# A graph convolution that gathers each edge tile once and sums spans of 16 nodes from spread harmonics

**Trace summary.** The page is one execution under the profiler, slowest core; times in us unless marked ns, Lnnn a source line. Parts: engine busy times, 40 slices in busy tenths (PEclk is TensorE's granted clock), DMA queues, the critical chain, the costliest instruction groups (busy, mean ns, idle before and its releaser), DMA issues. The chain is left out here.

```text
span 4389.7 us, 61670 instructions
## 1 busy us (share of the span) xinstructions
PE 3054.0 (70%) x12623; PEld 1670.4 (38%) x12624; DVE 2211.4 (50%) x5706; ACT 808.7 (18%) x2034; POOL 2620.6 (60%) x2752
## 2 busy tenths in 40 slices
PE   1067777588867878887888869998555556655557
PEld 0022222255523333333333326665444444444444
DVE  7799999766655566655555551222222222222221
ACT  2011111167721111111111110000111111111111
POOL 0066767666237677767767757630576777776661
PEclk9599999899989889988888879998555555555555
DMA  7010110011000000000000001100222221122331
GB/s 272 0 32 23 23 23 22 22 24 23 7 13 16 16 16 16 16 16 16 16 16 16 16 14 24 24 10 0 39 37 36 37 37 38 38 35 36 36 36 12
DMA packets 280900, 126.09 MB, mean 29 GB/s; under 512 B 210638, under 2 KB 264398, under 8 KB 278606
## 3 DMA queue, kind: packets, MB, share of 16 engines
q0 software_dynamic: 80800, 56.75, 8.1%
q1 hardware_dynamic: 200078, 69.07, 6.8%
HBM read 82.08 MB, written 42.31 MB: 28 GB/s over the span
## 5 line engine op out<-in xcount | busy, mean ns | idle before, releaser
L891 POOL DMA_INDIRECT conv_feat<-features,conv_src x861 | 939.3, 1091 | 388.0 <-issue 246.7
L936 PE MATMUL conv_ps_agg<-room 128*128 128x512 f32 x1722 | 963.6, 687 | 254.5 <-PEq L75 244.9
L1299 POOL DMA_INDIRECT edge_half<-half_rows,edge_idx x880 | 846.6, 962 | 364.3 <-issue 260.0
L919 DVE TENSOR_TENSOR room<-conv_feat,conv_sh 128x512 f32<-128x512 f32 x861 | 597.7, 694 | 411.3 <-DVEq L75 312.2
L936 PEld LDWEIGHTS conv_ps_agg<-room 128*128 128x128 f32 x1722 | 331.9, 215 | 867.6 <-issue 860.4
L538 PE MATMUL adja_ps<-adja_hot_key,adja_hot_low 128*128 128x512 bf16 x2000 | 455.0, 351 | 284.7 <-PEq L75 257.6
L1378 PE MATMUL edge_ps_s<-edge_hid,edge_hot 128*128 128x64 f32 x1760 | 415.3, 418 | 263.3 <-PEq L75 263.3
L1378 PEld LDWEIGHTS edge_ps_s<-edge_hid,edge_hot 128*128 128x128 f32 x1760 | 406.1, 330 | 358.7 <-issue 343.3
L484 POOL DMA_INDIRECT sorted_edges<-adja_pay,adja_place x416 | 418.3, 1006 | 185.5 <-issue 97.6
L528 DVE TENSOR_SCALAR adja_hot_key<-room 128x800 bf16<-128x800 int16 x1000 | 496.3, 496 | 0.0
L1334 DVE TENSOR_TENSOR edge_pre<-edge_ps_h,edge_half 128x256 f32<-128x256 f32 x220 | 93.3, 424 | 746.1 <-DMA edge_half<-half_rows,edge_idx 635.8
(11 more groups left out here) (281 smaller groups left out, 2849.2 us busy)
## 6 DMA issues: line engine op xcount, KB each, us to landing
sorted_edges<-setu_blank SPq DMA_DIRECT2D x16, 1258.0 KB, 22.7
edge_pay<-sorted_edges SPq DMA_DIRECT2D x222, 68.0 KB, 2.0
edge_half<-half_rows,edge_idx POOLq DMA_INDIRECT x880, 2.4
conv_feat<-features,conv_src POOLq DMA_INDIRECT x861, 2.4
adja_pay<-pay_in SPq DMA_DIRECT2D x104, 68.0 KB
sorted_edges<-adja_pay,adja_place POOLq DMA_INDIRECT x416
harmonics<-setu_sh SPq DMA_DIRECT2D x1, 6272.0 KB, 16.7
conv_sh<-harmonics SPq DMA_DIRECT2D x123, 32.0 KB
```

The lines of the kernel that those rows point to most:

```text
L891: pool.indirect_dma_start(feat[:, j, :], None, a.h, bass.IndirectOffsetOnAxis(src[:, j:j + 1], 0)).then_inc(s_feat[j], 16)
L919: v.tensor_tensor(msg[:, k, :].rearrange("p (i k) -> p i k", k=NSH), feat[:, j, :].unsqueeze(2).to_broadcast([P, D, NSH]), sh[:, j, :].uns ...
L936: nc.tensor.matmul(ps_agg[:, :], hot[:, j, :], msg[:, j, :], start=first, stop=True, skip_group_check=True).then_inc(s_edge_free, 1)
L1299: pool.indirect_dma_start(half[:, q, j, :], None, a.half, bass.IndirectOffsetOnAxis(idx[:, q, j:j + 1], 0)).then_inc(s_half[q], 16)
```

**Timings so far.**

| what | value |
|---|---|
| median of three runs | 4404.95 us (4394.31 to 4413.08) |
| the profiled execution | 4391.81 us, span 4389.7 us |
| convolution's gathers, first to last start | 1266.7 to 2592.8 us |
| granted TensorE clock, 2000 to 2500 us (convolution) | 0.88; PE busy 400.36 of 500 us |
| granted TensorE clock, 3100 to 4200 us (edge stage) | 0.50; PE busy 641.99 of 1100 us |
| busy in 2000 to 2500 us: VectorE, ScalarE, GpSimd | 294.67, 62.88, 353.62 us |
| a load of 68 KB in the edge stage, issue to landing | 2.0 us |
| a gather of the convolution, issue to landing | 2.4 us |

**Task.**

```python
def real_sh_l3(vec): ...            # 16 harmonics of each edge's direction
Y = real_sh_l3(edge_vectors)        # (100000, 16)
msg = node_features[sources][:, :, None] * Y[:, None, :]           # (100000, 32, 16)
agg = jax.ops.segment_sum(msg, targets, num_segments=n_atoms)
out = agg.reshape(n_atoms, -1) @ W + b
...
x = x + _L1_gnn_ref(h, edge_attr_3, edge_index, L1_gnn_W, L1_gnn_b)
```

**Modification.** Each of the 784 tiles is gathered once, in order, into a ring of two slots of seven tiles; SyncE stores each slot to a buffer in HBM. Nodes are handled in 200 spans of 16. For each span ScalarE's queue loads seven tiles of gathered rows and of harmonics (more rounds of seven if the span needs them), as soon as those tiles are stored. VectorE makes a one-hot matrix of 128x(7x16) in PSUM and spreads the harmonics by it: 128x(7x16x16). TensorE multiplies the gathered rows (128x32, as weights) by the spread harmonics (128x256), each of four tiles into another quarter of the PSUM partitions; a product with zeros clears the sums first. ScalarE copies the sums out for each span, and each block is multiplied by the weights without transposes. The table of bounds is made for spans, and the blank rows of setup are written in 32 stores for 16. Of the diff the removed lines and declarations are shown in part.

```diff
@@ setup @@
-BLANK = 74
+BLANK = 37
+CW = 16
+NC16 = NP // CW
...
+        PER = P // CW
+        COLS = P // D
+        QS = range(2)
...
-        msg = m.room[:, 0:GT * FAN].rearrange("p (j c) -> p j c", c=FAN)
-        hot = m.room[:, GT * FAN:GT * (FAN + P)].rearrange("p (j c) -> p j c", c=P)
...
+        src = m.hw[:, :, :].rearrange("p h c -> p (h c)")[:, 0:T].bitcast(I32)
+        ring = sb("ring", [P, 2, UN, D], F32)
...
+        spread = [w[:, 0:UN * CW * NSH].rearrange("p (j n k) -> p j n k", n=CW, k=NSH) for w in (m.room, m.wide)]
+        SIDE = NSH // 2
+        agg = [w[:, UN * CW * NSH:UN * CW * NSH + SIDE * P].rearrange("p (k n) -> p k n", n=P) for w in (m.room, m.wide)]
+        FEAT = UN * CW * NSH + SIDE * P
+        HARM = FEAT + UN * D
+        feat = [w[:, FEAT:HARM].rearrange("p (j c) -> p j c", c=D) for w in (m.room, m.wide)]
+        sh = [w[:, HARM:HARM + UN * NSH].rearrange("p (j k) -> p j k", k=NSH) for w in (m.room, m.wide)]
...
+        junk = ctx.enter_context(nc.psum_tensor("conv_junk", [P, NP // 4], F32))
+        hot = [ctx.enter_context(nc.psum_tensor(f"conv_hot{i}", [P, UN, CW], F32)) for i in QS]
+        ps = [ctx.enter_context(nc.psum_tensor(f"conv_ps{i}", [P, CW, NSH], F32)) for i in QS]
...
+        s_row, s_ring, s_in, s_free, s_spread, s_full, s_read = (
+            [sem(f"{n}{i}") for i in QS] for n in ("s_row", "s_ring", "s_in", "s_free", "s_spread", "s_full", "s_read"))
...
+            both = eng.value_load(m.tab[0:1, bass.ds(b * PER + (CHI + i), 1)], min_val=1024 * UN,
+                                  max_val=1024 * (T + 1) - 1)
+            lo = eng.snap(both & 1023, min_val=0, max_val=T - UN)
+            hi = eng.snap(lo + (both >> 10) - (UN - 1))
...
         @block.sync
...
+            for j in range(COLS):
+                sp.dma_start(w4[j * D:(j + 1) * D, :, :], a.w1.rearrange("(d k) n -> d k n", k=NSH)).then_inc(s_w, 16)
...
+            got = sp.alloc_register("gathered")
+            sp.reg_mov(got, 0)
+            with sp.Fori(0, T // UN // 2) as g:
+                sp.reg_add(got, got, 16 * UN)
+                count = sp.snap(got, min_val=16 * UN, max_val=8 * T)
+                for q in QS:
+                    sp.wait_ge(s_row[q], count)
+                    sp.dma_start(a.feats[:, bass.ds(g * (2 * UN * D) + q * UN * D, UN * D)],
+                                 ring[:, q, :, :].rearrange("p t k -> p (t k)")).then_inc(s_stored, 16)
+                    take(sp, s_stored, 16)
+                    sp.sem_inc(s_ready, UN)
+                    sp.sem_inc(s_ring[q], 1)
...
         @block.gpsimd
...
+            pool.iota(lane[:, :], [[1, CW]], base=0, channel_multiplier=0,
...
-            tiles = pool.value_load(m.tab[0:1, DALL:DALL + 1], min_val=3 * UN * NB, max_val=T * NB)
...
-                        pool.indirect_dma_start(feat[:, j, :], None, a.h,
-                                                bass.IndirectOffsetOnAxis(src[:, j:j + 1], 0)).then_inc(s_feat[j], 16)
+            pool.wait_ge(s_src, 1)
+            for g in range(T // UN):
+                q = g % 2
+                if g >= 2:
+                    take(pool, s_ring[q])
+                for j in range(UN):
+                    pool.indirect_dma_start(ring[:, q, j, :], None, a.h,
+                                            bass.IndirectOffsetOnAxis(src[:, g * UN + j:g * UN + j + 1], 0)).then_inc(s_row[q], 16)
...
         @block.vector
...
+            def run(ins):
+                ins.then_inc(s_step, 1)
+                take(dve, s_step)
+            def expand(q, t):
+                run(v.tensor_scalar(rel[:, q, :], m.ends[:, bass.ds(t, UN), 0], base[:, 0:1], None, ALU.subtract))
+                run(v.tensor_tensor(hot[q][:, :, :], lane[:, :].unsqueeze(1).to_broadcast([P, UN, CW]),
+                                    rel[:, q, :].unsqueeze(2).to_broadcast([P, UN, CW]), ALU.is_equal))
+                take(dve, s_in[q], 32)
+                v.tensor_tensor(spread[q], hot[q][:, :, :].unsqueeze(3).to_broadcast([P, UN, CW, NSH]),
+                                sh[q].unsqueeze(2).to_broadcast([P, UN, CW, NSH]), ALU.mult).then_inc(s_spread[q], 1)
+            run(v.tensor_copy(src[:, :], m.ends[:, :, 1]))
+            dve.sem_inc(s_src, 1)
+            run(v.memset(none[:, :], 0.0))
+            dve.sem_inc(s_none, 1)
+            run(v.memset(base[:, :], 0.0))
...
-                        v.tensor_tensor(msg[:, k, :].rearrange("p (i k) -> p i k", k=NSH),
-                                        feat[:, j, :].unsqueeze(2).to_broadcast([P, D, NSH]),
-                                        sh[:, j, :].unsqueeze(1).to_broadcast([P, D, NSH]),
...
-                        v.tensor_scalar(hot[:, k, :], lane[:, :], rel[:, j:j + 1], None, ALU.is_equal).then_inc(s_edge, 1)
...
+                for i in range(PER):
+                    lo, hi = bounds(dve, b, i)
+                    with dve.Fori(lo, hi, UN) as t:
+                        expand(i % 2, t)
+                    run(v.tensor_scalar(base[:, :], base[:, :], float(CW), None, ALU.add))
...
+            v.tensor_reduce(m.outdeg[:, :], outs[:, :, :], X, ALU.add)
...
         @block.tensor
...
-                nc.tensor.matmul(ps_agg[:, :], hot[:, j, :], msg[:, j, :], start=first, stop=True,
...
+            def visit(q):
+                take(pe, s_spread[q])
+                for j in range(UN):
+                    k = j % COLS * D
+                    last = nc.tensor.matmul(ps[q][k:k + D, :, :].rearrange("p n k -> p (n k)"), feat[q][:, j, :],
+                                            spread[q][:, j, :, :].rearrange("p n k -> p (n k)"),
+                                            start=False, stop=True, skip_group_check=True)
+                last.then_inc(s_free[q], 1)
+            def window(b, i):
+                lo, hi = bounds(pe, b, i)
+                take(pe, s_read[i % 2])
+                nc.tensor.matmul(ps[i % 2][:, :, :].rearrange("p n k -> p (n k)"), none[:, :],
+                                 m.adjT[:, 0, 0:CW * NSH], start=True, stop=True, skip_group_check=True)
+                with pe.Fori(lo, hi, UN):
+                    visit(i % 2)
+                pe.drain().then_inc(s_full[i % 2], 1)
...
             def incoming(b):
...
             def weights():
...
+                take(pe, s_agg)
...
+                for k in range(NSH):
+                    last = nc.tensor.matmul(ps_o[:, :], agg[k // SIDE][:, k % SIDE, :], w4[:, k, :], start=False, stop=k == NSH - 1)
...
+            for q in QS:
+                pe.sem_inc(s_free[q], 1)
+                pe.sem_inc(s_read[q], 1)
...
+            take(pe, s_none)
+            for i in range(PER):
+                window(0, i)
+            pe.wait_ge(s_w, 16 * (COLS + 1))
...
+                incoming(b)
+                window(b, 0)
...
+                for i in range(1, PER):
+                    window(b, i)
...
         @block.scalar
...
+            def outgoing(b, i):
+                nc.scalar.activation(junk[:, :], m.adjT[:, bass.ds(b, 1), i * (NP // 4):(i + 1) * (NP // 4)].squeeze(1),
...
+            def received(b):
+                take(act, s_deg)
+                nc.scalar.activation(m.indeg[:, bass.ds(b, 1)], ps_d[:, 0:1], ACT.Copy).then_inc(s_deg_free, 1)
...
             def weighted(b):
...
+            def sums(i):
+                take(act, s_full[i % 2])
+                for side in range(2):
+                    last = nc.scalar.activation(agg[side][:, :, i * CW:(i + 1) * CW],
+                                                ps[i % 2][:, :, side * SIDE:(side + 1) * SIDE].rearrange("p n k -> p k n"),
+                                                ACT.Copy)
+                last.then_inc(s_read[i % 2], 1)
+            def load(b, i):
+                q = i % 2
+                lo, hi = bounds(act, b, i)
+                with act.Fori(lo, hi, UN) as t:
+                    take(act, s_free[q])
+                    act.wait_ge(s_ready, act.snap(t + UN, min_val=UN, max_val=T))
+                    act.dma_start(feat[q].rearrange("p t k -> p (t k)"),
+                                  a.feats[:, bass.ds(t * D, UN * D)]).then_inc(s_in[q], 16)
+                    act.dma_start(sh[q].rearrange("p t k -> p (t k)"),
+                                  a.sh[:, bass.ds(t * NSH, UN * NSH)]).then_inc(s_in[q], 16)
+            def rest(b, first):
+                for i in range(1, PER):
+                    load(b, i)
+                    if i == 1 and not first:
+                        weighted(b - 1)
+                    sums(i - 1)
+                    if i % 2 == 0:
+                        outgoing(b, i // 2 - 1)
+                outgoing(b, PER // 2 - 1)
+            load(0, 0)
...
+            rest(0, True)
...
+                load(b, 0)
+                sums(PER - 1)
+                act.drain().then_inc(s_agg, 1)
...
+                rest(b, False)
+            sums(PER - 1)
+            act.drain().then_inc(s_agg, 1)
...
@@ kernel @@
```

(144 more changed lines are left out.)

49 lines of the change are left out of this document (3 added, 46 removed).

**Estimate beforehand.** The gathers were taken to bound the convolution: 980 us, plus 10 for waits, 15 for short products and 40 after the last gather, so 1326 becomes about 1045 us; setup loses 5. 4400 - 276 gives about 4125 us, range 4070 to 4235.

**Outcome.** Faster: a run takes 2.7% less time than it did.

The changed kernel takes 4284.5 us (4259.1 to 4310.5) against 4404.5 us (4394.3 to 4413.1): a ratio of 0.973 with an interval of 0.968 to 0.977, so 2.7% faster. The forecast was 4125 us. Executions that lie over 1.5% above the fastest of their kernel are left out of the ratios.

A forecast was written before the change was run, and what follows sets the result against it.

The forecast's parts named there:

- The step on the gathers: Convolution: 784 gathers at 0.95 us busy and 0.30 us idle between two need 980 us.
- waits and short products: Convolution: 10 us for waits at the ring, 15 us for short products that keep both operands in SBUF.
- The step that failed: Convolution: 200 spans, 4.4 us each with two buffers, keep up, barely, with gathers at 5.0 us for four tiles.
- 40 us after the last gather: Convolution's end: seven spans left after the last gather, with their store and loads, take 40 us.
- the forecast's sum for the convolution: Convolution: gathers, waits, short products and the spans left at the end bring 1326 us to about 1045 us.
- The pace inside a block: Convolution spans: load, products and copy take 8.8 us in turn, 4.4 us a span with two buffers.
- a TensorE term that was too large: Convolution span: seven TensorE products of 256 columns take 3.9 us if they don't overlap.
- My strongest way to slower: Convolution: half TensorE clock, column groups not overlapping; 8.0 us a span, 4680 us in all; chance of any slowdown 0.06.
- 5 us to setup: Setup stage: the change loses 5 us there.

**Why the forecast had the direction right and missed the size.**

**What made the kernel faster is the place of one operand.** VectorE's long product, with both operands in SBUF, holds up the gathers that GpSimd issues. Four kernels show it. Before the change the kernel took about 4400 us. With its harmonics copied to PSUM, and the sums of the out-degrees made in quarters to make room for them, it took 4316.9 us, and its gathers 949 ns for 1091. With the whole new structure, but the one-hot operand in SBUF, it took 4414.6 us, and its gathers 1276 ns. With both it takes 4284.5 us, and its gathers 947 ns. So gathering once and summing spans gain nothing in total as long as the long product reads both operands from SBUF: a gather then takes as much as 2.79 us beside the product of 2.03 us. In the convolution alone, from the first gather to the end of the last addition, they gain 33 us even then (1304.8 us for 1338.0); with the operand in PSUM it takes 1178.2 us, so the operand is worth 127 of the 160 us by which the convolution got shorter. The Trainium skill, page "SBUF — State Buffer", section "Who interferes with whom", says that a VectorE instruction with two SBUF inputs contends with a GpSimd instruction that reads SBUF, and that one with at most one SBUF input, outside the two-port modes, doesn't. The traces agree with both, with 2.59 us for a gather beside such a product and 0.95 us beside one that reads one operand from PSUM. The same section tells of a probe in which an elementwise instruction on two tensors (`tensor_tensor`) did not stall a DMA; for the indirect gathers here such a product does, and the measurement decides.

**The step on the gathers was right.** I took 784 gathers at 0.95 us and 0.30 us of idle time, 980 us, and 25 us for waits and short products; they took 990 us at 947 ns each, so 10 of the 25 us were needed. That the long product no longer stretches them was read rightly from the edge stage of the kernel before.

**The step that failed: that the spans keep up with the gathers.** I added load, product, sum and copy to 4.4 us a span and took this for all 200 spans, with 40 us after the last gather. The border between two blocks was left out of that sum without a reason. There TensorE makes 16 products of the block's weights, two records each at half clock, 7.2 us in all, ahead of the next span's products. In the kernel before, four products and four transposes of a block came to 1.7 us of TensorE's time:

```profile
L966 PE MATMUL conv_ps_o<-conv_w,conv_aggT 128*128 128x32 f32 x200 | 26.6, 277 | 13.4 <-PEq L75 13.4
...
L961 PE MATMUL conv_ps_t<-ident,conv_agg 128*128 128x128 f32 x100 | 15.1, 273 | 1.5 <-PEq L75 1.5
```

ScalarE, in whose order the copies out and the loads stand, waits 10.7 us until the result is there. A block takes 45.9 us instead of the 39.6 us that its gathers need. The spans fall behind by some 6 us with each block and end 188 us after the last gather's start. The convolution took 1178 us, 133 us more than the 1045 us forecast. With 15 of the 16 products left out, a block took 40.1 us, the convolution 1035 us, the end followed the last gather by 45 us, and the kernel took 4132.3 us: then the forecast's sum for the convolution holds. The border also holds TensorE's sums of the degrees, 3.27 us a block, and ScalarE's reading of them, which stayed and were not in the sum either.

**The pace inside a block was near, in part by luck.** The shortest spans took 4.2 us; others inside a block took up to 5.1 us. The seven TensorE products took 1.93 us where I had 3.9. The load and the copy were estimates, 2.2 and 0.6 us: in a round of one buffer 2.3 us passed from the load's issue to the spread product, and 1.3 us from the end of the TensorE products to the next load. The round took 7.8 us for the 8.8 of the sum, so a TensorE term that was too large covered others that were too small.

**Half the clock came, but the column groups overlap.** My strongest way to slower was half the clock and column groups that don't overlap, 8.0 us a span. Half the clock was granted all through the convolution, with TensorE busy 590.53 of the 960 us from 1340 to 2300. But the column groups, the quarters of the PSUM partitions into which four tiles' products go, overlap: the seven products of 256 columns took 1.93 us together, 0.28 us each, where one of 256 columns with weights of 128 columns takes 1.14 us at the same clock in the edge stage. Their fourteen records, 632 ns each in the mean, lie within those 1.93 us. The Trainium skill, page "TensorEngine Tiling (Array Packing)", section "Tiling Modes", says that different tiles can run their weight loads and products in parallel. The trace agrees with that. With eight products of zeros added to each span the mean clock rose to 0.72 and the seven products of many spans fell to 1.06 us, but the convolution with the added work was no shorter (1186 us).

**A term that was not in the sum: the stages around the convolution.** I gave 5 us to setup and nothing to the rest; in the profiled execution they lost 78 us, 60 of them in attention, whose code is the same. Its 24 blocks after the first took 402.3 us for 342.6, with a lower granted clock. Busy time by engine between 980 and 1080 us, granted clock after POOL's share, of the kernel before and of the one after:

```profile
980.00:1080.00 100.00, 85.96 (x802) 56.55 (x798) 65.71 (x182) 70.54 (x118) 68.05 (x85) 0.97 0.10 23
```

```profile
980.00:1080.00 100.00, 87.87 (x678) 56.51 (x678) 56.79 (x153) 59.81 (x101) 68.10 (x84) 0.80 0.10 23
```

TensorE is busy for about as long in both, but with 678 records for 802, and gets 0.97 of its clock in one and 0.80 in the other. In four other profiles of kernels with the change the same blocks took 359 to 395 us, and in three of kernels with the old convolution 343. Writing the blank rows in 32 stores, alone in the kernel before, left them at 342.7 us. The changed kernel with the one-hot operand back in SBUF, an edit that lies behind the attention, was granted 0.98 in the same 100 us and took 359 us for the blocks. So the same code runs at either clock, and what lowers it is open. The median of the changed kernel lies 26 us below the profiled execution, so the share of this in the median is smaller. The convolution fell by 160 us and the median by 120, so I estimate that the other stages cost some 40 us in a usual execution. Of the 160 us by which the forecast missed, some 120 then lie in the convolution, which it had falling by 281 us, and some 35 in the other stages.

**What to carry to other kernels.**

Beside gathers that GpSimd issues, look at the spread of their durations: here a minimum of 0.94 us with a mean of 1.09 came from VectorE's products with two SBUF operands, and one operand in PSUM gave that time back. Where the gathers are then the bound, sum what follows them by the block and not by the step. A few slow products at the border of two blocks, on which an engine waits that also issues loads, used up over half of the gain here: without 15 of the 16 the time was 152 us lower, where the change as it stands gained 120 us.

**What the runs showed of the hardware.**

- How much longer the gathers take isn't in proportion to VectorE's busy time. Products of 0.69 us, busy 598 us in all (kernel before, below), cost 861 gathers 122 us; products of 2.03 us, busy 405 us in all, cost 784 gathers 258 us. The long products themselves were not slowed (2025 ns with the operand in PSUM, 2026 with it in SBUF).

```profile
L919 DVE TENSOR_TENSOR room<-conv_feat,conv_sh 128x512 f32<-128x512 f32 x861 | 597.7, 694 | 411.3 <-DVEq L75 312.2 <-issue 86.9 <-PE conv_ps_agg L936 8.9
```

- Seven float32 products with weights of 32 columns, spread over four column groups, took 1.93 us at half clock: 0.28 us for one, a quarter of the 1.14 us of a product with 128 columns of weights.
